# Jobs beside a scan: none in the macros that load weight slabs, more in the others, and decayed C written over its decay

**Trace summary.** How to read it: one execution, slowest core, us unless ns; L and a number is a source line. 1 busy time by engine, 2 the same in 40 slices (tenths; PEclk the granted TensorE clock), 3 DMA queues, 4 the chain that set the end, 5 groups by cost and what they waited for, 6 DMA issues and landing times.

```text
span 4956.9 us, 66386 instructions; the slowest of 8 cores (4908.0 to 4956.9 us)
## 1 busy us (share of the span) xinstructions
PE 4644.1 (94%) x23985; PEld 2221.4 (45%) x24284; DVE 2263.1 (46%) x2700; ACT 1389.1 (28%) x1996; POOL 634.0 (13%) x684
## 2 busy tenths in 40 slices
PE   5988989989899699999999999988899999999999
PEld 3444445445445345544444444433344444444444
DVE  6666877768678522236666666544410000000000
ACT  6656666666666334421000000000000000000000
POOL 1223333223333200000000000000000000000000
PEclk8999999999999899999999999999999999999999
DMA  8677686786787699857777777777632222222333
GB/s 210 153 167 179 179 187 175 184 184 166 188 185 174 201 302 302 279 188 230 229 229 229 229 227 229 260 226 227 222 111 77 77 77 77 77 77 77 111 117 113
DMA packets 252641, 883.90 MB, mean 178 GB/s; under 512 B 35280, under 2 KB 55824, under 8 KB 219424
## 3 DMA queue, kind: packets, MB, share of 16 engines
q1 hardware_dynamic: 130368, 476.11, 34.2%
q10 hardware_dynamic: 78480, 234.43, 15.7%
q0 software_dynamic: 43472, 169.09, 11.7%
HBM read 747.14 MB, written 174.59 MB: 186 GB/s over the span
## 4 chain that ended last, share of the span: by engine, by line
PE 80%; DMA 11%; DVE 4%; issue 2%; ACT 2%; ACTq 1%; SPq 0%; POOLq 0%; DVEq 0%
PE pb L1405 35%; PE pb L609 16%; PE pb L1424 15%; PE pb L1122 8%; DMA out<-arena 2%; DMA arena<-eac_s 2%; DMA arena<-dec_s 2%; DMA arena<-wg 1%; DVE arena L737 1%; PE pb L641 1%; ACTq L1235 1%; DMA arena<-x 1%; DMA arena<-wu 1%; PE pb L663 1%; PE pb L645 1%
## 5 line engine op out<-in xcount | busy, mean ns | idle before, releaser
L1405 PE MATMUL pb<-arena 128*128 128x512 bf16 x8128 | 1754.9, 379 | 2.0 <-DVE arena L1441 2.0
L1405 PEld LDWEIGHTS pb<-arena 128*128 128x128 bf16 x8128 | 795.3, 98 | 961.0 <-issue 2.5
L609 PE MATMUL pb<-arena 128*128 128x512 bf16 x5052 | 1160.0, 381 | 14.6 <-ACT arena L930 9.5
L1424 PE MATMUL pb<-arena 128*128 128x512 bf16 x4014 | 899.0, 384 | 52.1 <-DVE arena L1453 29.7
L609 PEld LDWEIGHTS pb<-arena 128*128 128x128 bf16 x5120 | 498.5, 98 | 586.1 <-issue 26.3
L1492 ACT ACTIVATE arena<-pb,c_scal 128x1024 bf16<-128x1024 f32 x128 | 142.4, 1113 | 2113.1 <-PE pb L1405 1571.3
L1441 DVE TENSOR_TENSOR arena<-arena,pb 128x1024 bf16<-128x1024 bf16 x128 | 156.2, 1221 | 1124.8 <-PE pb L1405 1108.1
L1424 PEld LDWEIGHTS pb<-arena 128*128 128x128 bf16 x4096 | 403.4, 99 | 547.7 <-issue 77.3
L737 DVE SCALAR_TENSOR_TENSOR arena<-arena,c_convw 128x512 f32<-128x512 bf16 (+2 forms) x576 | 504.8, 876 | 74.3 <-ACT arena L908 33.9
L1122 PE MATMUL pb<-arena 128*128 128x512 bf16 x1992 | 472.3, 380 | 29.5 <-DMA arena<-wo_b 18.8
L1337 DVE SCALAR_TENSOR_TENSOR arena<-arena,c_scal 128x2048 bf16<-128x2048 f32 x192 | 451.5, 2352 | 20.8 <-DVE arena L1334 0.9
(11 more groups left out here) (126 smaller groups left out, 3027.9 us busy)
## 6 DMA issues: line engine op xcount, KB each, us to landing
tern_s<-arena POOLq DMA_DIRECT2D x192, 512.0 KB, 8.2
arena<-tern_s SPq DMA_DIRECT2D x192, 512.0 KB, 4.0
arena<-wd ACTq DMA_DIRECT2D x128, 512.0 KB, 8.7
arena<-wu SPq DMA_DIRECT2D x64, 1024.0 KB, 5.8
arena<-wg SPq DMA_DIRECT2D x64, 1024.0 KB, 8.3
arena<-wd SPq DMA_DIRECT2D x64, 1024.0 KB, 7.6
arena<-wps POOLq DMA_DIRECT2D x80, 512.0 KB, 14.3
arena<-wu SPq DMA_DIRECT2D x65, 512.0 KB, 5.6
```

Of the source, the lines that this page charges most:

```text
L609: mm = e.matmul(self.pb[n % 3], w[:, k * 128:(k + 1) * 128], self.xlnT()[:, k, tb * 512:(tb + 1) * 512], start=(k == 0), stop=(k == 15))
L1405: mm = e.matmul(self.pb[b + 2 * part + blk], self.ring(t)[:, k * 128:(k + 1) * 128], self.xT()[:, 4 * blk:4 * blk + 4, k, :], start=(k == ...
L1424: mm = e.matmul(self.pb[tt], self.h(8 * g8 + es)[:, tt * 128:(tt + 1) * 128], self.ring(2 * m + es // 4)[:, (es % 4) * 512:(es % 4 + 1) * ...
```

**Old kernel.**

| what | value |
|---|---|
| time, median of 3 runs | 4960.58 us (4958.9 to 4966.19) |
| the profiled execution | 4958.47 us; span of its slowest core 4956.9 us |
| spans of the 8 cores | 4908.0 to 4956.9 us |
| PE / DVE / ACT / POOL busy over the span | 94% / 46% / 28% / 13% |
| projection matmuls, L609 | x5052, 1160.0 us |
| PE matmuls in the other six 50 us windows with a hole, at 250, 650, 850, 1050, 1250, 1450 us | 165, 217, 218, 175, 184, 217 |
| DMA issues of weight slabs in the whole kernel (`wps`) | x80, 512.0 KB, 14.3 us to landing |

**Computes.**

```python
x = x + mamba(layernorm(x))       # one sequence per core
x = x + ffn(layernorm(x))

def mamba(u):                     # INTER 4096, 64 heads of 64, 8 groups, state 128
    gate, hBC, dt = split(u @ in_proj_w)
    hs, B, C = split(silu(conv4(hBC)))
    dt = softplus(dt + dt_bias); A = -exp(A_log) * dt
    # by chunks, cum = cumsum(A):
    Y_diag = (C B^T * exp(segment_sum(A))) @ (hs*dt)
    Y_off  = C @ state * exp(cum)          # "decayed C" times the state
    state  = state * decay + (B * decay)^T @ (hs*dt)
    y = (Y_diag + Y_off + D*hs) * silu(gate)
    return norm_w * (y * rsqrt(mean(y*y))) @ out_proj_w

def ffn(x):                       # DE 8192
    # ternary(w): s = mean(|w|); clip(round(w/s), -1, 1) * s
    return (silu(x @ ternary(W_up)) * (x @ ternary(W_gate))) @ ternary(W_down)
```

**Patch.** Jobs are numbered by the halves that have any: the halves of macros 3, 7, ... 27, and the first two, have none. ScalarE does four jobs in each other half, VectorE three in two of three such halves and two in the third. ScalarE's jobs get two buffers for |w| and two for out_proj_w (the second of these in the place of the decayed-C buffers). Decayed C is written over the broadcast decay that it was made from, and the next load of that decay waits for the step that reads it. The scaled out_proj_w slabs are waited for in pairs.

```diff
     def Chbuf(self, q):
-        return self.at(161, q, 1024)
+        return self.eac(q)
...
-                if 0 in steps:
-                    self.dve_job(e, steps[0])
+                self.dve_jobs(e, 2 * m + hf, 0)
...
-                if 1 in steps:
-                    self.dve_job(e, steps[1])
+                self.dve_jobs(e, 2 * m + hf, 1)
                 if m < 32:
                     self.dve_conv(e, v + 2)
+                self.dve_jobs(e, 2 * m + hf, 2)
...
+    def job_half(self, hh):
+        rest = hh < 2 or hh >= 64 or (hh // 2 % 4 == 3 and hh < 62)
+        return None if rest else hh - 2 - (0 if hh >= 62 else 2 * (hh // 8)) - (14 if hh >= 62 else 0)
+
+    def first_job(self, hh):
+        p = self.job_half(hh)
+        return None if p is None else 4 * p
+
+    def abs_buf(self, a):
+        return self.vf((104, 196)[a % 2], 1024)
+
+    def wo_buf(self, w):
+        return self.vf((161, 200)[w % 2], 1024)
...
+    def close_job(self, e, i):
+        n, k = divmod(i - 1, 3)
+        if k == 2:
+            e.wait_ge(self.s_job, i)
+            e.dma_start(out=self.wo_half(self.wo_b, n), in_=self.wo_buf(n).bitcast(BF16)[:, 0:1024]
+                        ).then_inc(self.s_wow[n % 2], 16)
+        elif 2 * n + k + 2 < 128:
+            e.wait_ge(self.s_job, i)
+            self.load_abs(e, 2 * n + k + 2)
+        if i % 3 == 2 and 3 <= i and i // 3 + 1 < 64:
+            e.wait_ge(self.s_wow[(i // 3 - 1) % 2], 16 * ((i // 3 - 1) // 2 + 1))
+            self.load_wo_half(e, i // 3 + 1)
...
+    def vjob_at(self, hh, part):
+        p = self.job_half(hh)
+        return None if p is None or (part == 2 and p % 3 == 2) else 8 * (p // 3) + 3 * (p % 3) + part
...
         for q in range(128):
-            if q < 127:
-                self.load_dve_job(e, q + 1)
+            first = (q + 5) % 2 == 0
+            for part in ((0,) if first else (2,) if q else (0, 1, 2)):
+                self.next_dve_job(e, (q + 5) // 2, part)
             e.wait_ge(self.s_yev, q + 1)
...
+            if first:
+                self.next_dve_job(e, (q + 5) // 2, 1)
...
+    def next_dve_job(self, e, hh, part):
+        v = self.vjob_at(hh, part)
+        if v is not None and v < 127:
+            self.load_dve_job(e, v + 1)
...
     def load_eac(self, e, q):
         g, c = divmod(q, 16)
         if q >= 2:
-            e.wait_ge(self.s_ch, q - 1)
+            e.wait_ge(self.s_y, q - 1)
...
-            e.wait_ge(self.s_wo[k], 16)
+            if k % 2 == 0:
+                e.wait_ge(self.s_wo[k // 2], 32)
```

More of the change, by code:

```diff
@@ L182, in declare @@
         self.s_const = s("const_landed")
-        self.s_jl = [s(f"job_landed{i}") for i in range(3)]
+        self.s_jl = [s("abs_job_landed0"), s("abs_job_landed1")]
+        self.s_jw = [s("wo_job_landed0"), s("wo_job_landed1")]
         self.s_job = s("job_done")
@@ L187, in declare @@
         self.s_vjob = s("vector_job_done")
-        self.s_wow = s("wo_written")
+        self.s_wow = [s("wo_written0"), s("wo_written1")]
         self.s_jd = [s(f"down_job_landed{i}") for i in range(4)]
@@ L236, in declare @@
         self.s_scast = s("state_cast")
-        self.s_wo = [s(f"wo_slab_landed{i}") for i in range(32)]
+        self.s_wo = [s(f"wo_slabs_landed{i}") for i in range(16)]
         self.s_yn = [s("yn_landed0"), s("yn_landed1")]
@@ L800, in act_fused @@
                 steps, ahead = dict(self.steps_of(m, hf)), dict(self.steps_of(m, hf + 1))
-                v, n, job = 6 * m + 3 * hf, 10 * m + 5 * hf, 3 * (2 * m + hf) - 3
+                v, n, job = 6 * m + 3 * hf, 10 * m + 5 * hf, self.first_job(2 * m + hf)
                 if m < 32:
@@ L805, in act_fused @@
                     self.act_state(e, last)
+                if job is not None:
+                    self.act_job(e, job)
                 if m < 32:
-                    if job >= 0:
-                        self.act_job(e, job)
                     self.act_gate(e, n + 1)
@@ L811, in act_fused @@
                     self.act_evict(e, v + 1, n + 2)
[L812 to L815, removed]
                 if 0 in ahead:
@@ L819, in act_fused @@
                     self.act_state(e, steps[0])
+                if job is not None:
+                    self.act_job(e, job + 1)
+                if m + hf == 0:
+                    self.act_dt_tables(e)
                 if m < 32:
[L821 to L824, removed]
                     self.act_evict(e, v + 2, n + 3)
-                    self.load_job(e, job + 4)
                 if 1 in ahead:
@@ L828, in act_fused @@
                     self.act_exp(e, ahead[1])
+                if job is not None:
+                    self.act_job(e, job + 2)
                 if m < 32:
-                    if job >= 0:
-                        self.act_job(e, job + 2)
                     self.act_gate(e, n + 4)
[L833 to L836, removed]
                     self.act_silu(e, v + 1)
+                if job is not None:
+                    self.act_job(e, job + 3)
@@ L838, in act_fused @@
+                if m < 32:
                     self.act_silu(e, v + 2)
[L839 to L843, removed]
-                last = steps.get(1)
[L845 to L853, removed]
+                if 2 * m + hf == 1:
+                    for i in range(2):
+                        self.load_abs(e, i)
+                        self.load_wo_half(e, i)
@@ new lines, in act_fused @@
+                last = steps.get(1)
+        self.close_job(e, 192)
+        for i in range(2):
+            e.wait_ge(self.s_wow[i], 16 * 32)
+    def job_half(self, hh):
[6 more added lines that the diff above has]
+        return self.vf((104, 196)[a % 2], 1024)
@@ L860, in sum_col, with load_abs @@
         return self.sums[:, o:o + 1]
[L862 to L872, removed]
+    def load_abs(self, e, a):
+        e.dma_start(out=self.abs_buf(a), in_=self.wtile(a)[:, 0:1024]).then_inc(self.s_jl[a % 2], 16)
@@ new lines, in load_wo_half @@
+    def load_wo_half(self, e, w):
+        e.dma_start(out=self.wo_buf(w), in_=self.wo_half(self.wo, w)).then_inc(self.s_jw[w % 2], 16)
+    def close_job(self, e, i):
[10 more added lines that the diff above has]
+            self.load_wo_half(e, i // 3 + 1)
@@ L874, in act_job @@
     def act_job(self, e, i):
         n, k = divmod(i, 3)
-        e.wait_ge(self.s_jl[k], 16 * (n + 1))
+        if i:
+            self.close_job(e, i)
         if k < 2:
-            e.activation(self.job_out(i), self.job_buf(i), AF.Abs,
-                         accum_out=self.sum_col(2 * n + k, 0)).then_inc(self.s_job, 1)
-        else:
-            e.activation(self.job_out(i), self.job_buf(i), AF.Identity,
+            a = 2 * n + k
+            e.wait_ge(self.s_jl[a % 2], 16 * (a // 2 + 1))
+            e.activation(self.abs_buf(a).bitcast(BF16)[:, 0:1024], self.abs_buf(a), AF.Abs,
+                         accum_out=self.sum_col(a, 0)).then_inc(self.s_job, 1)
+        else:
+            e.wait_ge(self.s_jw[n % 2], 16 * (n // 2 + 1))
+            e.activation(self.wo_buf(n).bitcast(BF16)[:, 0:1024], self.wo_buf(n), AF.Identity,
@@ L882, in act_job, with dve_jobs @@
                          scale=self.c["nwcol"][:, n // 2:n // 2 + 1]).then_inc(self.s_job, 1)
[L884 to L887, removed]
+    def vjob_at(self, hh, part):
+        p = self.job_half(hh)
+        return None if p is None or (part == 2 and p % 3 == 2) else 8 * (p // 3) + 3 * (p % 3) + part
+    def dve_jobs(self, e, hh, part):
+        q = self.vjob_at(hh, part)
+        if q is not None:
+            self.dve_job(e, q)
@@ L1026, in sp_fused @@
         self.load_dve_job(e, 0)
-        self.load_job(e, 0)
         for q in range(2, 4):
@@ L1235, in act_out @@
             e.dma_start(out=self.wo_slab(k), in_=self.wo_b[k * 128:(k + 1) * 128, :]
-                        ).then_inc(self.s_wo[k], 16)
+                        ).then_inc(self.s_wo[k // 2], 16)
         st = self.st2
```

**After the run.** The kernel needs nearly the same time, 0.44% less.

The changed kernel takes 4944.76 us (median of 6 runs) against 4963.14 us for the kernel before; the ratio is 0.9956, 95% interval 0.9936 to 0.9975. Forecast were 4870 us and a range of 4825 to 4920 us.

The account below looks back on a forecast made before the run. TensorE was taken to bound the scan stage, about 100 to 1690 us. From 4960.6 us, 110 us off for closed holes and 20 us added for late evictions gave 4870 us, range 4825 to 4920 us.

Parts of the forecast that it names:

- the holes: Scan, seven macros that load weight slabs: about 125 us of missing TensorE matmuls, nearly nine tenths to close, -110 us.
- The third job: Scan, two of three halves of the other macros: VectorE waits 3.7 us and works 1.2 us more, +20 us in all.
- the catching up: Scan: VectorE, about 2.4 us behind after three jobs, recovers in the half with two jobs and in the resting macro.
- ScalarE's fourth job: Scan, halves outside the slab-loading macros: one more ScalarE job fits in its slack; no time was added for it.
- The strongest way to the other side: Scan: a load of 10 us makes 32 halves about 4 us late, 128 us, ending near 4980 us; chance of slower 0.04.
- The estimate of the load: Scan, VectorE's job buffer: the third job's load starts at 592.0 us, when job two ends, and takes 6.2 us.
- Decayed C in place: Scan: writing C times decay in place costs nothing, since that load already comes after the product's last reader.
- The pairs of output slabs: Output projection: waiting for its slabs in pairs costs about a microsecond.

**Why the prediction was wrong.**

The forecast had three terms: the holes, in which TensorE stood still in the slab-loading macros, close for 110 us; VectorE's third job gives 20 us back; the rest is nothing. The main cause of the small outcome is the second term. The third job waits on a load that cannot be issued before the second job, 2.5 us of convolution earlier, has freed the only buffer. That wait, 5.5 us in the mean, cost the scan all that the closed holes brought.

- **The holes.** In the seven macros that load weight slabs TensorE had stood still while decay rows were late, 91.1 us of waits. The change was expected to win 110 us there, of about 125 (the forecast's 761 missing matmuls should read 740, which are 123 us). It won 98.5 us: the fourteen halves of these macros took 413.6 us before and 315.1 us after, and the wait for decay rows fell to 14.4 us. By matmuls in the windows with holes, 1989 in place of 1360, it is 105 us. Right in cause, and nearly in size.
- **The third job.** The rise was put at 20 us, from a wait of 3.7 us in each half with a third job, and on the ground that VectorE would catch up in the halves with two jobs and in the resting macros. This is the step that failed, in both parts. The wait was 5.5 us in the mean and every one of the 32 third jobs had it, since the load took 8.0 us from its issue to the job's start and not 6.2. And the catching up hardly came: the halves with three jobs took 26.3 us in the mean and those with two 22.2 us, where all such halves had taken 22.5 us before. Together the 47 halves outside the slab-loading macros took 1168.5 us in place of 1057.2, so 111 us were lost and not 20. The forecast's own figures did not give 20 either: 3.7 us of wait and 1.2 us of work against 2.3 us of idle time leave VectorE 2.6 us behind (it says 2.4), which is 83 us over 32 halves, and nothing was worked out to show that three quarters of it would be made up.
- **How the wait reached TensorE.** VectorE had 2.30 us of idle time ahead of the next scan step, and 0.52 us elsewhere in the half that was read. TensorE, by the code, has only three projection banks and one bank of transposes between itself and the engines that read them. After the change it waited 46.4 us for VectorE to read that bank of transposes, a wait that its list before the change does not show; with only the third job's load left out, it was 3.4 us.
- **What shows it.** With the third job kept and its load left out the kernel took 4823.5 to 4838.5 us, the scan ended 119 us sooner than in the changed kernel, and a half with three jobs took 22.4 us. So the third job's 1.2 us of work is free, as is ScalarE's fourth job. With nothing left out and the third job merely moved to the head of the half, three of four runs took 4894 to 4901 us, and 64 us less waiting ended the scan 58 us sooner. That run had the same traffic, so the wait costs by itself; that the traffic had no share at all in the 119 us is not shown.
- **The strongest way to the other side** was told as this very mechanism: a load of 10 us, halves 4 us late, +128 us. It came about, with 111 us, and the load needed no 10 us for it: 8.0 us in the mean made the halves with three jobs 3.8 us longer.
- **The estimate of the load** was a median of 6.2 us over a usual stretch of the kernel before. The Trainium skill, page "SBUF — State Buffer", section "The DMA setup-cost knee", fits a transfer as about 2 us and its bytes over 436 GB/s; an estimate by it for 512 KB is 3.2 us. The measured times decide here, 4.6 to 13.0 us for the loads of third jobs, and even 3.2 us would have been longer than the 2.5 us of convolution.
- **ScalarE's fourth job** was expected to fit, and it does: with VectorE's jobs put back to two per half and the rest of the change kept, the kernel took 4868.7 us and the scan ended at 1618.0 us against 1690.6 before, 73 us sooner.
- **VectorE's half by itself** is a loss: put on the kernel before alone it gave a ratio of 1.0144, with 150.6 us of job waits.
- **Decayed C in place** was taken as free. Nothing contradicts it: VectorE's waits for the broadcast decay were 110.9 us before and 58.5 us after. It was not run by itself.
- **The pairs of output slabs** were taken to cost a microsecond. They bring 2 to 3 us in the output stretch (528.3 us against 530.5, and 527.7 against 530.9) and change the whole time by nothing that is measured (ratio 1.001).

So the measured 0.44% is what remains where a gain of about 106 us (98.5 us in the slab-loading macros, and 7.7 us because the scan's first full half begins sooner, at 165.6 us and not 173.3) and a loss of 111 us cancel in the scan. In the two traces the scan ends 8.4 us later in the mean of the cores and the part behind it is 12.9 us shorter. That is 4.5 us for the mean core; the slowest core ended 14.4 us sooner because the cores lay closer together (4913.9 to 4942.5 us, before 4908.0 to 4956.9). The pairs account for 2 to 3 us behind the scan; the cause of the shorter first down projection, some 3 to 13 us, stays open.

**What to carry to other kernels.**

When jobs are packed more densely beside a main loop, their least distance counts, not their number per turn: with a single buffer each job needs the landing time of its load between itself and the one ahead, and a wait in an engine's queue, which issues in program order, holds up everything behind it. The Trainium skill, page "Trainium Kernel Development and Optimization", section "Best Practices", asks for double buffers to overlap DMA with compute; here ScalarE's jobs, which got two buffers for each kind, waited 11 us for their weight tiles in the whole scan, and VectorE's, which kept one, waited 180 us. A second buffer for VectorE's jobs was not run. A change of two symmetric halves should be priced, and run, one half at a time. Time that a saturated engine lost does not come back in a lighter turn: TensorE was 49.68 of 50 us busy in a usual stretch before, and the halves with two jobs took 22.2 us after the change against 22.5 before.

**What the runs showed of the hardware.**

- In a usual stretch of the changed kernel, 550 to 650 us, VectorE's loads of 512 KB took 4.2 and 6.4 us at the median. Those behind which a third job stood waiting took 4.6 to 13.0 us up to the job's start, 8.0 us in the mean over the scan: a job that depends on its load meets that value, not the median of a stretch.
- Taking the jobs out of the slab-loading macros brought a slab's landing from 17.3 to 9.7 us while the DMA engines stayed 0.93 busy and moved less, 148 GB/s in place of 179.
- ScalarE's jobs have waits that hardly show: `ACT arena L896` waited for weight tiles nine times, 11.0 us in all, beside 128 jobs.
- Two kernels that are the same up to the end of the scan ended it 12 us apart in the mean of the cores (1699.0 and 1687.0 us), and another two 14.5 us apart in the mean of cores 0 to 3 (1687.4 and 1701.9 us), so a single trace can't settle a stage to better than that.
